# Two-layer FFN kernel on one core: the second layer's turns start three units later, and lora_b's gating moves to the last downs

### What is the reference?

```python
# x: (64, 32, 512) f32
def layer0(x, cond):                                  # first layer
    h = gelu(gelu(cond @ W0 + b0) @ W1 + b1)
    att = softmax(h @ W2 + b2)                        # (64, 8)
    y = einsum('boi,bih->boh', einsum('bk,koi->boi', att, weight), x) + (att @ bias_k)[:, :, None]
    gate, up, down = [(codes - zeros) * scales ...]   # 4-bit codes, 512 x 1792, 512 x 1792, 1792 x 512
    return (silu(y @ gate) * (y @ up)) @ down
def layer1(x, cond):                                  # second layer
    y = conv1d(x, weight, 9 taps, pad 4, 4 groups) + (cond @ c_weight.T)[:, :, None] + fside[None, :, None]
    A, B = einsum('bn,nri->bri', gate, lora_A), einsum('bn,nor->bor', gate, lora_B)   # 8 gates, 16 loras, rank 32
    return y @ kernel + bias + (y @ A.T) @ B.T + (y @ A_shared.T) @ B_shared.T
x = x + layer0(x, cond)
x = x + layer1(x, cond)
```

### What was edited?

The lora_a gating goes from units 45 to 48 to units 48 to 51, lora_b's from units 50 and 51 to step 56, one half ahead of the downs of unit 54 and one behind them. The turns and all that follows them start three units later, ax and the linear tiles two steps later. Kernel split k is at units and steps 48, 49, 57 and 58 (before: 52, 54, 55 and 56). ScalarE's silu is put ahead of the context from CTX_AT on; within a step ax comes ahead of the convolution. The low part of shared_b is made block by block, and buffers in `load` and `wgu` move so that they don't overlap.

```diff
-LORA_A_AT, LORA_B_AT = UNITS - 11, UNITS - 6
-TURN_AT = UNITS - 8
+LORA_A_AT, LORA_B_AT = UNITS - 8, UNITS
+KERNEL_AT = (UNITS - 8, UNITS - 7, UNITS + 1, UNITS + 2)
+TURN_AT = UNITS - 5
 SPLIT_AT = TURN_AT + 1
 CONV_AT = TURN_AT + 2
 CTX_AT = TURN_AT + 3
 BACK_AT = TURN_AT + 4
-KERNEL_AT = (UNITS - 4, UNITS - 2, UNITS - 1, UNITS)
-AX_AT = UNITS + 1
-LIN_AT = UNITS + 2
+SHARED_AT = UNITS + 2
+AX_AT = UNITS + 3
+LIN_AT = UNITS + 4
...
-    if 0 <= v - LORA_B_AT < 2:
-        out.append((("lora_b", v - LORA_B_AT), "dve2"))
+    if v == LORA_B_AT:
+        out.append((("lora_b", 1), "dve2"))
     if 0 <= v - LIN_AT < TB * C:
         out.append((("lin", *divmod(v - LIN_AT, C)), "dve2"))
+    if v >= AX_AT and (v - AX_AT) % C == 0 and (v - AX_AT) // C < TB:
+        out.append((("ax", (v - AX_AT) // C), "dve2"))
     if 0 <= v - CONV_AT < NQ:
         out.append((("conv", v - CONV_AT), "act2"))
-    if v >= AX_AT and (v - AX_AT) % C == 0 and (v - AX_AT) // C < TB:
-        out.append((("ax", (v - AX_AT) // C), "dve2"))
...
     for u in range(STEPS):
         tb, it = divmod(u, IT)
+        if u == LORA_B_AT:
+            add("dve2", "lora_b", 0)
...
-            return load[:, 0:512] if k == 0 else load[:, 1536 + 512 * k:2048 + 512 * k]
+            return load[:, (0, 1536, 1024, 2048)[k]:(0, 1536, 1024, 2048)[k] + 512]
...
-        shb_f = load[64:96, 1024:1536]
+        shb_f = load[64:96, 3072:3584]
...
-        cin = wgu[:, 3072:5152].rearrange("p (s h b m) -> p s h b m", s=2, h=2, b=QB)
-        kr = wgu[:, 5152:9248].rearrange("p (h k c m) -> p h k c m", h=2, k=PH, c=C)
-        br = wd[0:96, 0:4096].rearrange("p (t h c m) -> p h t c m", h=2, t=TB, c=C)
+        cin = wgu[:, 7168:9248].rearrange("p (s h b m) -> p s h b m", s=2, h=2, b=QB)
+        kr = wgu[:, 3072:7168].rearrange("p (h k c m) -> p h k c m", h=2, k=PH, c=C)
+        br = wd[0:96, 2048:6144].rearrange("p (t h c m) -> p h t c m", h=2, t=TB, c=C)
...
-        backs = (load[:, 1536:2048], load[:, 3584:4096])
+        backs = (load[:, 1536:2048], load[:, 0:512])
...
-            sp.dma_start(shb_f, shared[64:96, 0:H]).then_inc(shared_in, 16)
+            for k in range(1, PH - 1):
+                sp.dma_start(k_f(k), k_raw[:, 512 * k:512 * (k + 1)]).then_inc(k_rest_in[k - 1], 16)
...
             is_filled(sp, "lora_b", 1)
-            for k in range(1, PH):
-                sp.dma_start(k_f(k), k_raw[:, 512 * k:512 * (k + 1)]).then_inc(k_rest_in[k - 1], 16)
+            sp.dma_start(shb_f, shared[64:96, 0:H]).then_inc(shared_in, 16)
+            sp.dma_start(k_f(PH - 1), k_raw[:, 512 * (PH - 1):512 * PH]).then_inc(k_rest_in[PH - 2], 16)
...
             def second_layer_first(v):                                  # ScalarE
...
-                if at_step(v, LORA_B_AT + 1, 2):
-                    lora_b_hi(v - LORA_B_AT - 1)
...
-                if at_step(v, CTX_AT, NQ):
-                    add_ctx(v - CTX_AT)
             def second_layer_last(v):
+                if v == LORA_B_AT + 1:
+                    lora_b_hi(1)
                 if at_step(v, SPLIT_AT, NQ):
                     turned_hi(v - SPLIT_AT)
                 if v in KERNEL_AT:
                     kernel_hi(KERNEL_AT.index(v))
...
-                if v == LORA_B_AT + 4:
+                if v == SHARED_AT:
+                    act.wait_ge(shared_in, 32)
                     act.activation(br[64:96, 0, :, :, :].rearrange("p t c m -> p t (c m)"),
...
                 second_layer_first(u)
+                if CTX_AT <= u <= UNITS:
+                    silu(u - 1)
+                if at_step(u, CTX_AT, NQ):
+                    add_ctx(u - CTX_AT)
                 if u < UNITS:
                     first_group(u, 0)
-                if 1 <= u <= UNITS:
+                if 1 <= u < CTX_AT:
                     silu(u - 1)
+                if u == LORA_B_AT + 1:
+                    lora_b_hi(0)
...
-                    pool.wait_ge(k_lo, PH - 1 if u == UNITS else PH)    # GpSimd, ahead of lora_pads
+                    pool.wait_ge(k_lo, 2)
...
-                if at_step(v, LORA_B_AT + 1, 2):                        # VectorE, second_layer_first
-                    lora_b_lo(v - LORA_B_AT - 1)
+                if v == LORA_B_AT + 1:
+                    lora_b_lo(0)
...
             def second_layer_last(v):                                   # VectorE
+                if v == LORA_B_AT + 1:
+                    lora_b_lo(1)
                 if at_step(v, TURN_AT, NQ):
                     turn(v - TURN_AT)
                 if at_step(v, CTX_AT, NQ):
                     turn_back(v - CTX_AT)
-                if v == UNITS:
-                    shared_b_lo()
+                if at_step(v, SHARED_AT, TB):
+                    shared_b_lo(v - SHARED_AT)
```

More of the change, by code:

```diff
@@ L501, in linear @@
                     is_freed(pe, "lora_b", tb // 2)
-                    if tb == 0:
-                        pe.wait_ge(sh_b_lo, 1)
+                    pe.wait_ge(sh_b_lo, tb + 1)
                 for n, (w, x) in enumerate(THREE):
@@ L679, in kernel_hi @@
                 if k == 0:
-                    is_filled(act, "up", UNITS - 5, G - 1)
+                    is_filled(act, "up", UNITS - 8, G - 1)
                 act.activation(kr[:, 0, k].rearrange("p c m -> p (c m)"), k_f(k), ACT.Copy).then_inc(k_hi, 1)
@@ L700, in second_layer_last @@
                 if v == LORA_A_AT + 1:
-                    act.wait_ge(shared_in, 32)
+                    act.wait_ge(shared_in, 16)
                     act.activation(ar[:, 0, :, :, 64:96], sha_f.unsqueeze(2).to_broadcast([P, PH, TB, R]),
                                    ACT.Copy).then_inc(sh_hi, 1)
-                if v == LORA_B_AT + 4:
+                if v == SHARED_AT:
+                    act.wait_ge(shared_in, 32)
                     act.activation(br[64:96, 0, :, :, :].rearrange("p t c m -> p t (c m)"),
@@ L938, in turn_back @@
                     dve.wait_ge(back_lo, q - 1)
-                if q == 1:
-                    is_filled(dve, "lora_b", 1)
+                if q < 2:
+                    dve.wait_ge(k_lo, 2 - q)
                 dve.transpose(backs[q % 2], couts[q % 2]).then_inc(back_done, 1)
@@ L963, in lora_b_lo, with shared_b_lo @@
                 last.then_inc(freed["dve2"], 1)
-            def shared_b_lo():
+            def shared_b_lo(tb):
                 dve.wait_ge(sh_hi, 2)
-                dve.tensor_tensor(br[64:96, 1, :, :, :].rearrange("p t c m -> p t (c m)"),
-                                  shb_f.unsqueeze(1).to_broadcast([R, TB, H]),
-                                  br[64:96, 0, :, :, :].rearrange("p t c m -> p t (c m)"),
+                dve.tensor_tensor(br[64:96, 1, tb, :, :].rearrange("p c m -> p (c m)"), shb_f,
+                                  br[64:96, 0, tb, :, :].rearrange("p c m -> p (c m)"),
                                   ALU.subtract).then_inc(sh_b_lo, 1)
@@ L1086, in _ @@
                     dve.tensor_tensor(convw[:, 1, :], conv_f, convw[:, 0, :], ALU.subtract).then_inc(conv_lo, 1)
-                if u == TURN_AT - 1:
+                if u == TURN_AT:
                     dve.memset(cin[:, :, :, :, 0:130:129].rearrange("p s h b e -> p (s h b) e").bitcast(F32),
```

### What does the profiler show before the change?

The page is one execution under the profiler, slowest core; times in us unless marked ns, Lnnn a source line. Parts: engine busy times, 40 slices in busy tenths (PEclk is TensorE's granted clock), DMA queues, the critical chain, the costliest instruction groups (busy, mean ns, idle before and its releaser), DMA issues. The chain is left out here.

```text
span 490.1 us, 6746 instructions
## 1 busy us (share of the span) xinstructions
PE 465.1 (95%) x2037; PEld 371.9 (76%) x2037; DVE 392.0 (80%) x595; ACT 283.8 (58%) x529; POOL 340.6 (69%) x276
## 2 busy tenths in 40 slices
PE   5989999999999999999999999998999789999997
PEld 3868888878887888887788887876687567777775
DVE  3789999989999799999988999895699776262431
ACT  5556687657666766676766656655468734243210
POOL 2886897669999878999977998885478893110000
PEclk9989999999999999999999999999999979999999
DMA  8463543340000002000002000020100001011112
GB/s 319 147 216 125 178 167 103 156 187 2 1 1 1 1 1 88 0 2 0 0 3 93 27 0 1 1 88 0 65 2 0 1 1 43 21 44 43 66 43 86
DMA packets 11316, 28.45 MB, mean 58 GB/s; under 512 B 1264, under 2 KB 1776, under 8 KB 10000
## 3 DMA queue, kind: packets, MB, share of 16 engines
q1 hardware_dynamic: 11136, 27.76, 16.3%
q10 hardware_dynamic: 144, 0.26, 0.1%
HBM read 23.82 MB, written 4.19 MB: 57 GB/s over the span
## 5 line engine op out<-in xcount | busy, mean ns | idle before, releaser
L898 DVE SCALAR_TENSOR_TENSOR acc<-psum,kc,acc 128x512 f32<-128x512 f32 x336 | 235.4, 745 | 20.4 <-PE psum L423 18.6
L423 PE MATMUL psum<-mixed,wgu 128*128 128x512 f32 x896 | 246.4, 393 | 2.5 <-DVE wd L960 2.5
L423 PEld LDWEIGHTS psum<-mixed,wgu 128*128 128x128 f32 x896 | 167.8, 189 | 40.5 <-DVE wd L960 3.3
L435 PE MATMUL psum<-hid,wd 128*128 128x512 f32 x448 | 140.5, 398 | 11.2 <-POOL hid L798 9.1
L810 POOL TENSOR_TENSOR resid<-resid,part 128x512 f32<-128x512 f32 x112 | 144.8, 1293 | 2.1 <-ACT part L599 2.0
L587 ACT ACTIVATE acc<-psum,kc 128x512 f32<-128x512 f32 x112 | 76.8, 687 | 66.4 <-PE psum L423 55.1
L792 POOL TENSOR_TENSOR acc<-acc 128x512 f32<-128x512 f32 x56 | 74.2, 1325 | 54.9 <-ACT acc L579 53.5
L435 PEld LDWEIGHTS psum<-hid,wd 128*128 128x128 f32 x448 | 84.4, 191 | 33.4 <-issue 7.4
L909 DVE SCALAR_TENSOR_TENSOR resid<-psum,kc,resid 128x512 f32<-128x512 f32 x112 | 83.1, 743 | 0.2
L599 ACT ACTIVATE part<-psum,kc 128x512 f32<-128x512 f32 x112 | 76.4, 682 | 2.5 <-PE psum L435 2.5
L798 POOL TENSOR_TENSOR hid<-acc,hid 128x512 fp32r<-128x512 f32 x56 | 72.4, 1294 | 0.7 <-ACT hid L592 0.7
(11 more groups left out here) (103 smaller groups left out, 324.6 us busy)
## 6 DMA issues: line engine op xcount, KB each, us to landing
load<-codes SPq DMA_DIRECT2D x22, 256.0 KB, 3.6
resid<-codes SPq DMA_DIRECT2D x20, 256.0 KB, 3.3
load<-x_rows SPq DMA_DIRECT2D x4, 1024.0 KB, 5.8
resid<-x_phase SPq DMA_DIRECT2D x4, 1024.0 KB, 5.8
out<-part SPq DMA_DIRECT2D x16, 256.0 KB, 2.0
load<-lora_a SPq DMA_DIRECT2D x1, 1024.0 KB, 4.8
load<-k_raw SPq DMA_DIRECT2D x4, 256.0 KB, 3.2
load<-lora_b SPq DMA_DIRECT2D x1, 1024.0 KB, 4.8
```

The source lines that it names most:

```text
L423: last = pe.matmul(t, wgu_v[:, it, kind, g, :], mixed_v[:, tb % 2, half, g, :], start=(half == 0), stop=(half == 1))
L435: last = pe.matmul(t, wd_v[:, it, c, :], hid[:, u % HBUF, half, :], start=(half == 0), stop=(half == 1))
L898: dve.scalar_tensor_tensor(a, bank(name, u, g), sgu[:, u % IT, kind, g:g + 1], a, ALU.mult, ALU.add).then_inc(freed["dve"], 1)
```

### How long did it take before?

| what | value |
|---|---|
| time, median of 3 | 491.75 us (490.28 to 491.99) |
| the profiled execution: its time, its span | 491.9 us, 490.1 us |
| TensorE (PE) busy | 465.1 us, 95% |
| VectorE (DVE) busy | 392.0 us, 80% |
| GpSimd (POOL) busy | 340.6 us, 69% |
| ScalarE (ACT) busy | 283.8 us, 58% |

### What was predicted before the run?

The prediction took TensorE, busy for 95% of the span, to bound the kernel. It summed 491.75 - 10.9 (waits and slow matmuls gone) + 5 (new idle time) = 485.8, said 485.5 us, range 482 to 489.5.

### Did it help?

Change in run time: -0.85%.

The changed kernel takes 486.53 us (median of 6, 485.78 to 488.5), the one before 491.11 us (median of 6). The ratio is 0.9915, 95% interval 0.9898 to 0.9932: faster by 0.85%, or 4.6 us by the medians. The forecast was 485.5 us, range 482 to 489.5. The profiled execution took 485.88 us, its span is 484.1 us (490.1 before).

A forecast was written before the change was run, and what follows sets the result against it.

The forecast's parts named there:

- What would go: 10.9 us: TensorE's idle time and slow stretches around the last units, 2.5 + 6.0 + 2.4 us; nearly all expected to go.
- hid in the last units (6.0 us before): Downs of the last units wait 6.0 us for GpSimd's hid, the longest time 4.3 us.
- lora_b's bank (2.5 us): In units 50 and 51, projections wait 2.5 us for the bank that VectorE's L960 gives back.
- the 2.4 us of half-clock matmuls: After the hid gap the clock falls: last downs 3.75 us instead of 2.08, next convolution 2.98 instead of 2.27.
- four reasons: Around the last hid: three turns and a kernel split moved out, silu ahead of the context, lora_b's halves filling the wait.
- What would come back: 5 us, from ScalarE's queue ahead of the first ax: Steps 57 and 58: ScalarE has some 12 us of work before the first ax, TensorE about 7; 5 us new idle.
- The linear phase would stay as it is, but for under 1 us at the first ax: Ax ahead of conv hides the wait for L977, under 1 us; behind it lin and conv keep TensorE full.
- the other side: Steps 57 and 58: ScalarE's queue starves TensorE over 8 us, clock falls again (2.4 us), 493 us; chance of slower 0.06.

### Why the prediction came out right, and what in it was wrong

The main cause: the change removes 10.9 us of waits and slow matmuls of TensorE in the last units, and puts 10.2 us of new ones into the four steps behind them; what is left of the gain there is 1.7 us, and the linear phase adds 2.6 us, 2.0 of them in the first tile of three blocks. Together 4.3 us, where the median moved by 4.6 us (491.11 to 486.53). That the forecast of 485.5 us was near is in part luck, since two wrong sizes partly cancelled: 5.2 us more came back than it reckoned with, and the linear phase, where it saw nearly nothing, gave 2.6 us.

1. *What would go: 10.9 us.* Right in size. TensorE no longer waits for hid in the last units (6.0 us before) nor, in the middle of the units, for lora_b's bank (2.5 us), and the 2.4 us of half-clock matmuls behind the long wait went with it.

2. *Why it would go.* The forecast gave four reasons: three turns and a kernel split fewer ahead of the wait for the last hid, silu ahead of the context, and lora_b as filler. The first does not hold by itself. With the turns alone three units later the wait for the last hid stayed at 4.23 us and the kernel was 0.74% slower, since the convolutions then waited for their turned splits behind the units (1.36 and 2.56 us). With silu ahead of the context and one kernel split sooner, and nothing else, the wait fell from 4.27 to 2.99 us and the time by 2 us. With the whole change but lora_b behind the last downs, the wait was 2.43 us. So the freed queues bring hid sooner, and what remains goes because lora_b's matmuls keep TensorE busy: in the changed kernel the last hid ends 11.0 us behind the last projections, hardly sooner than the 11.9 us before, since lora_b's first half also puts off work that hid waits behind.

3. *What would come back: 5 us, from ScalarE's queue ahead of the first ax.* This is the term that was mis-sized: it measured 10.2 us, in three parts. The wait that the forecast meant, with the slow ax behind it, came to 5.4 us; what it had left out is a second wait, for a PSUM bank, which with its slow matmuls came to 4.8 us.
   - 3.25 us: the second down of unit 55 waits for a PSUM bank that lora_b's first half still holds. The forecast looked at who needs which data and not at the ring of banks. With the first half copied one step sooner this wait fell to 0.6 us, and the kernel took 483.55 us, 2.9 us less than the changed one.
   - 3.88 us: the first ax waits for the fourth back split, as foreseen, though not for ScalarE alone. With shared_b moved out of ScalarE's way the wait fell to 3.01 us only, because VectorE's half of the split stood behind a turn that waited for GpSimd.
   - 3.1 us: the granted clock fell behind both waits (0.66 between 380 and 385 us and between 390 and 395 us), which cost 1.5 us behind the first and 1.6 us behind the second. The forecast reckoned with such a fall on the other side only.

4. *The linear phase would stay as it is, but for under 1 us at the first ax.* It gained 2.6 us. The first linear tile of a block, from its start to the next tile, took 4.32, 3.99 and 4.00 us in blocks 0 to 2 and now takes 3.43 us in each, because TensorE no longer waits there for VectorE's low part of ax. Block 3's stayed at 4.0 us, with no convolution left to lie between ax and the tile. The forecast was right that ax ahead of the convolution hides this wait, but not by itself: with that order alone in the kernel before, the waits stayed at 1.3 us in all, the linear phase took 86.9 us instead of 86.8, and the 0.7 us by which that kernel was faster lay ahead of it. In block 0 VectorE's queue was held up by a turn. In the changed kernel it was not; no single run shows which of its other parts sees to that. The rest of the gain lies in the twelve matmuls of most linear tiles, which took 2.77 to 2.80 us before, from start to start, and take 2.72 to 2.77 us now.

What stays open: the twelve matmuls took as long as before with the order of ax alone and with the turns alone, so neither explains that they got shorter; no run tells whether it is the moved buffers. And of the 1.7 us in the last units 10.9 - 10.2 = 0.7 us is covered by the waits named here; the rest lies in gaps too small to name.

### What carries over to other kernels?

Work put into a wait as filler also takes a PSUM bank: count the ring forward from it to the tile that reuses the bank, and see that the copies which free it don't stand in an in-order queue behind something later (here a context that waited for a convolution; one step sooner was worth 2.9 us). A filler can also put off the very thing that is waited for: here lora_b's matmuls kept TensorE busy until the last hid was there, though hid itself came hardly sooner. Moving preparation later has to be paid for by work that covers the chain behind it; with the turns alone moved, the kernel lost 3.6 us to convolutions that waited for their input. And when a queue is named as the hold, look at every engine that writes part of the awaited tile: taking 1.9 us from ScalarE's queue shortened the wait by 0.9 us, since VectorE's was nearly as long.

### What did the runs show of the hardware?

The kernel before holds an overlap of VectorE and GpSimd in which both take longer, in its timeline of 378 to 412 us (L967 shared_b's low part, L820 a kernel split, L946 a back split):

```profile
394.25 3.13 DVE L967 TENSOR_TENSOR wd<-load,wd 32x2048 fp32r<-32x2048 f32 x1
395.18 3.34 POOL L820 TENSOR_TENSOR wgu<-load,wgu 128x512 fp32r<-128x512 f32 x1
...
403.44 1.29 POOL L820 TENSOR_TENSOR wgu<-load,wgu 128x512 fp32r<-128x512 f32 x1
...
403.60 1.68 DVE L946 TENSOR_TENSOR mixed<-load,mixed 128x512 fp32r<-128x512 f32 x1
```

Begun behind VectorE's operation, GpSimd's kernel split takes 3.34 us; it ends 1.14 us behind the end of that operation (397.38 to 398.52), so nearly all of its own work lies behind it. Begun 0.16 us ahead of VectorE's back split, the same split takes 1.29 us, and it is the back split that takes longer: 1.68 us, where another one takes 0.68 us (at 410.00 us). In the changed kernel, with L967 cut into four of 0.68 us, all four kernel splits take 1.27 to 1.29 us. The Trainium skill, "SBUF — State Buffer", section "SBUF: two separate sides", says that a VectorE operation with two SBUF inputs and a GpSimd operation that reads SBUF exclude each other for a whole instruction instead of sharing; by these rows the trace agrees.

The granted clock fell to a mean of 0.58 to 0.66 in the stretches of 5 us behind waits of 4.27, 3.25 and 3.88 us. Behind one of 2.43 us (lora_b behind the last downs) it stayed at 1.00 between 370 and 380 us, and with the turns alone late it fell to 0.67 between 395 and 400 us around a wait of 2.56 us. The longest of the down's matmuls, at the low clock, took 0.77 us, the median one 0.39 us. That is a ratio of nearly two, which fits the 1.2 and 2.4 GHz that the Trainium skill, "TensorE: Matmul & The Clock Gate", section "Part 1: The HAM clock gate (the "warmup" mystery)", gives as the two rates.
